# Softmax attention with float32 q and k in 32-row slots instead of stacked bf16 parts

## The chip, the cores and the metric

The kernel runs on one core of a Trainium2 chip. The time is the device time of one execution in microseconds. Five engines work side by side, each through its own list of instructions in order: PE (matrix products, with PEld for its weight loads), DVE (vector work), ACT (activations and copies out of PSUM), POOL and SP, which here only issues DMAs. They wait for each other by semaphores.

## The reference

For each of 8 inputs (750 tokens of 192 channels) the best 525 tokens are kept in order of a score. On them comes a linear attention with 64 random features for each of 12 heads (pass A here), and then a routed block (pass B), cut here to what the change touches:

```
h = einsum('becd,fd->becf', xg, w1) + b1        # dispatched back to tokens
x_mlp, x_qkv = h[..., :768], h[..., 768:]
q, k, v = x_qkv as (12 heads, 525 tokens, 16)
attn   = softmax(einsum('bhqd,bhkd->bhqk', q, k) * 16 ** -0.5)
x_attn = einsum('bhqk,bhkd->bhqd', attn, v)
x_mlp  = gelu(x_mlp)
o = concat([x_mlp, x_attn]) @ w2 + b2           # gated and added to x
```

## The kernel before

A setup ranks the tokens of all inputs and scatters them in order to DRAM. Then rounds follow. A full round holds pass C of one input (load and layer norm), pass A of the next older one and pass B of the one before it. Seven of the rounds hold both A and B; one last round holds B alone. Each pass is written for each engine as a generator that yields due times. The function `weave` merges the generators of an engine by these times (`AT` for pass A, `EARLY`, `PRE + step` and `ATT` for pass B) into one fixed list, so each engine executes A's and B's instructions in a written order. A barrier ends the round.

Pass B on PE: two transposes give yT; four projections give Q and K (`project`, 96 rows each), two more give V. ACT and DVE cut Q and K into three bf16 parts each (high, middle, low; POOL makes the low one). SP moves the parts to DRAM and back (`away`, `back`) so that for each head 7 blocks of 16 rows stand under each other in `sa` and `sk` (112 rows). One bf16 product over 112 rows then stands for a float32 product over 16. Meanwhile PE makes the MLP part (`pass_h`: g0 to g3 before step 0, g4 and g5 within the steps). Step 0 waits on `stack_b` until all 14 blocks have landed.

The attention of an input is 60 steps, one for a head and a tile of 105 tokens. `first` (L769) makes the scores of a step, 105 tokens against two halves of 263 (262) tokens, each half in a PSUM bank of its own. DVE takes each half's maximum (L1273). After 20 steps `maxima` negates the maxima of four heads and cuts them into three bf16 parts, `first_rows` (L781) transposes these, DVE copies them out, and SP writes them as three more rows under `sa`. OFF = 29 steps later `second` (L794) makes the transposed scores with the maximum taken off, ACT raises e to them (L984) into pT, and `weigh` (L808) multiplies four heads' pT with V, four 32-column tiles of the array beside each other, and adds up the denominators.

PSUM has 8 banks of 512 float32. Banks 0 to 3 belong to `first` and `second` during the steps (`attention_banks`): `first` uses two of them in turn (four between steps 7 and 26), `second` the two others, and all four after step 63. Pass A's products use banks 6 and 7, `weigh` banks 4 and 5. A matmul waits on `s1_free` or `s2_free` until the reader of its bank is done (`bank_free`, L440).

## Time and profile before

| | us |
|---|---|
| median of 3 runs (lowest, highest) | 2002.27 (1997.75, 2013.02) |
| span of the profiled execution | 2015.4 |
| PE busy | 1413.1 (70%) |
| DVE busy | 1048.1 (52%) |
| ACT busy | 603.2 (30%) |
| mean granted TensorE clock | 0.763 |

The profile is one execution; its span is 0.7% above the median. No engine is busy all the time, so the shares of the whole span do not tell what bounds the kernel: one has to look at a round. A steady round is the stretch from 504 to 726 us; the last round, which holds pass B alone, begins at 1834 us. In the rows, times are counted from the start of the span, and a clock of 1.00 is 2.4 GHz, 0.50 is 1.2 GHz.

### The profile page before, as it was taken

How to read it: one execution, taken by the hardware profiler on the slowest of the kernel's cores; microseconds unless marked ns; L12 is line 12 of the kernel's file. 1: busy time of each engine (PE TensorE's matmuls, PEld its weight loads, DVE VectorE, ACT ScalarE, POOL GpSimd, SP SyncE). 2: the span in 40 equal slices, each digit the busy share in tenths (PEclk: the TensorE clock that was granted, in tenths of full speed). 3: DMA queues.
4: the chain of work that ended last, by engine and by line, in shares of the span. 5: the costliest groups of instructions: out<-in, count | busy, mean ns of one | idle time of the engine just before them, and what ended most of it. 6: DMA issues, size and time to landing. Idle time of an engine off the chain costs nothing. (4 is left out here: it accounts for less than half of the span.)

```text
span 2015.4 us, 25766 instructions
## 1 busy us (share of the span) xinstructions
PE 1413.1 (70%) x9552; PEld 960.6 (48%) x9552; DVE 1048.1 (52%) x3123; ACT 603.2 (30%) x1497; POOL 424.6 (21%) x283
## 2 busy tenths in 40 slices
PE   0005636798768876897859877897769876883697
PEld 0004425555545554655635556555545654553445
DVE  3742083555635662656536663566355563666181
ACT  0001203153314512253314512351315431450244
POOL 4751322211203121301203120401212120310000
PEclk9996557589676977598756977598758966697779
DMA  3615009000640019001730027001910065000500
GB/s 118 162 57 82 9 27 151 11 2 27 102 76 3 28 35 144 2 8 37 113 50 2 27 58 121 2 10 36 141 22 1 27 95 82 3 9 19 81 1 10
DMA packets 84339, 100.32 MB, mean 50 GB/s; under 512 B 12561, under 2 KB 77693, under 8 KB 83366
## 3 DMA queue, kind: packets, MB, share of 16 engines
q1 hardware_dynamic: 78298, 89.16, 25.5%
q0 software_dynamic: 4608, 4.66, 0.8%
q10 hardware_dynamic: 1300, 4.70, 0.6%
q8 instruction: 86, 1.41, 0.3%
q14 instruction: 47, 0.39, 0.1%
HBM read 70.21 MB, written 27.32 MB: 48 GB/s over the span
## 5 line engine op out<-in xcount | busy, mean ns | idle before, releaser
L1273 DVE TENSOR_REDUCE mxh<-ps 105x1 f32<-105x263 f32 x960 | 357.4, 423 | 348.8 <-PE ps L769 343.1
L769 PE MATMUL ps<-sk,sa 112*105 112x263 bf16 x960 | 296.8, 391 | 131.8 <-DMA sk<-part_d 106.6
L984 ACT ACTIVATE pT<-ps 105x263 f32<-105x263 f32 x960 | 306.5, 397 | 195.2 <-PE ps L794 193.0
L769 PEld LDWEIGHTS ps<-sk,sa 112*105 112x105 bf16 x960 | 135.7, 161 | 275.9 <-issue 147.8
L794 PE MATMUL ps<-sa,sk 115*105 115x263 bf16 x960 | 231.0, 316 | 12.4 <-ACT pT L984 6.8
L621 PE MATMUL ps<-yT_nd,w_s 96*128 96x263 f32 (+3 forms) x640 | 205.7, 487 | 19.7 <-ACT gT_w L885 14.9
L1238 DVE SCALAR_TENSOR_TENSOR unread<-fk_nd,pr,tie 105x525 bf16<-105x525 f32 x160 | 180.3, 1194 | 18.8 <-issue 17.4
L611 PE MATMUL ps<-ident,xn 105*96 105x105 f32 x160 | 27.0, 329 | 210.5 <-PEq L1317 177.1
L621 PEld LDWEIGHTS ps<-yT_nd,w_s 96*128 96x128 f32 (+3 forms) x640 | 143.1, 231 | 64.3 <-issue 21.1
L794 PEld LDWEIGHTS ps<-sa,sk 115*105 115x105 bf16 x960 | 124.1, 137 | 89.1 <-ACT pT L984 77.8
L808 PE MATMUL ps<-pT,va 105*32 105x263 f32 x1920 | 141.2, 414 | 5.2 <-ACT pT L984 5.2
L1138 DVE TENSOR_REDUCE top<-ps 105x12 f32<-105x768 f32 x80 | 76.3, 955 | 119.8 <-PE ps L646 118.4
L611 PEld LDWEIGHTS ps<-ident,xn 105*96 105x96 f32 x160 | 20.8, 166 | 217.7 <-issue 207.4
L1011 POOL TENSOR_TENSOR rstd<-var_e,neg_half 105x5 f32<-105x5 f32 x24 | 28.9, 1203 | 440.6 <-DVE var_e L1105 440.5
L646 PE MATMUL ps<-proj_k,pk 112*105 112x64 bf16 (+1 forms) x960 | 96.2, 271 | 33.5 <-DMA pk<-sh_row 29.9
L646 PEld LDWEIGHTS ps<-proj_k,pk 112*105 112x105 bf16 (+1 forms) x960 | 96.9, 204 | 44.0 <-DMA pk<-sh_row 32.1
L1028 POOL TENSOR_SCALAR fk_nd<-fk_nd 105x768 f32<-105x768 f32 x40 | 85.5, 2137 | 120.1 <-ACT fk_nd L885 119.2
L865 PE MATMUL ps<-w2h_s,gT_w 128*105 128x192 f32 x480 | 94.3, 351 | 8.5 <-ACT sa L885 8.5
L1019 POOL TENSOR_TENSOR work<-work 96x526 bf16<-96x526 f32 x32 | 62.1, 1941 | 159.7 <-ACT work L918 159.7
L885 ACT ACTIVATE gT_w<-ps 128x526 f32<-128x526 f32 x48 | 27.5, 609 | 227.5 <-PE ps L621 227.4
L865 PEld LDWEIGHTS ps<-w2h_s,gT_w 128*105 128x105 f32 x480 | 85.8, 187 | 11.1 <-ACT sa L885 9.9
L885 ACT ACTIVATE fk_nd<-ps 105x768 f32<-105x768 f32 (+1 forms) x64 | 47.0, 735 | 134.4 <-PE ps L646 107.7
(155 smaller groups left out, 1816.9 us busy)
## 6 DMA issues: line engine op xcount, KB each, us to landing
pq<-part_d SPq DMA_DIRECT2D x56, 197.2 KB, 6.6
pk<-part_d SPq DMA_DIRECT2D x56, 197.2 KB, 8.5
sa<-part_d SPq DMA_DIRECT2D x56, 197.2 KB, 6.5
sk<-part_d SPq DMA_DIRECT2D x56, 197.2 KB, 7.7
part_d<-work SPq DMA_DIRECT2D x48, 197.2 KB, 6.2
fk_nd<-prob_row SPq DMA_DIRECT2D x8, 861.3 KB, 5.2
part_d<-gT_w SPq DMA_DIRECT2D x24, 197.2 KB, 5.9
part_d<-pT SPq DMA_DIRECT2D x24, 197.2 KB, 8.6
```

The costliest lines, as they stand in the source:

```text
L621: ins = pe.matmul(ps[0:m, k + i, 0:W2C], w[0:kk, g, c0:c0 + m], src[0:kk, g, W2C * i:W2C * (i + 1)], start=(g == 0), stop=(g == 1))
L646: ins = pe.matmul(ps[0:TP, k + h // 8, M * (h % 8):M * (h % 8 + 1)], src[0:depth, h, cols(t)], proj_k[0:depth, :], start=True, stop=True)
L769: pe.matmul(ps[0:TP, a_bank["s1", item], 0:n], sa[0:SK, h, cols(t)], sk[0:SK, h, W2C * half:W2C * half + n], start=True, stop=True).then_i ...
L794: pe.matmul(ps[0:TP, a_bank["s2", 2 * i + half], 0:W2C], sk[:, h, cols(t)], sa[:, h, W2C * half:W2C * (half + 1)], start=True, stop=True). ...
L808: ins = pe.matmul(ps[32 * j:32 * (j + 1), PV_BANK + half, 0:W2C], va[:, t, GH * g + j, :], pT[:, n % 2, j, W2C * half:W2C * (half + 1)], s ...
L865: pe.matmul(ps[0:TP, k, 0:C], gT[:, f, cols(t)], w2h_s[:, f, :], start=(f == 0), stop=False)
L885: takes(act.activation(dst, src, func, scale=scale), name)
L984: act.activation(pT[:, n % 2, i % GH, W2C * half:W2C * (half + 1)], ps[0:TP, a_bank["s2", 2 * i + half], 0:W2C], ACT.Exp, scale=DH ** -0.5 ...
L1028: pool.tensor_scalar(fk[:, t, :], fk[:, t, :], 1e-4, None, ALU.add).then_inc(q["eps_k"], 1)
L1138: takes(dve.tensor_reduce(top[:, i, t, :], wide(f"{pre}{t}").rearrange("p (h m) -> p h m", m=M), AX.X, ALU.max), f"{pre}{t}")
L1238: go(dve.scalar_tensor_tensor(out=place().bitcast(BF16)[:, 0:K], in0=prow[:, :, e], scalar=pr[:, 2, t, e:e + 1], in1=tie[:, t, :], op0=ALU ...
L1273: dve.tensor_reduce(mxh[:, h, t, half:half + 1], ps[0:TP, a_bank["s1", item], 0:W2C - half], AX.X, ALU.max).then_inc(q["s1_free"], 1)
```

## The change

Q and K stay float32. The weights of their projections are spread so that each head has a slot of 32 rows (16 used), four heads to 128 rows: three projections for Q and three for K, of 128 rows each. ACT copies each out of PSUM once, into `qs` and `ks`; for K the copy adds a bias that is one in row 16 of a slot. No parts, no trip to DRAM, no stacks.

`first` and `second` are float32 products over 16 (17) rows, each in a quarter of the array's rows. A step holds two heads of a tile (30 steps), and the two heads' products of one half go to two neighbouring banks under one semaphore. DVE reduces and ACT exponentiates both banks with one instruction of 2 x 263. The bank pair (0, 1) serves `first` and (2, 3) serves `second`; `first` has both pairs in steps 4 to 11 and `second` after step 31. So where both run, each has one pair only. The two interleave by halves. `maxima` is one reduction into `neg`; `first_rows` transposes it (five float32 transposes), and DVE adds the result to `qs`, where the slots' row 16 receives minus the maximum.

On PE, in the middle of the steps, between two `weigh`, stands before (ps is PSUM, what is behind the arrow are the operands, `[waits ...]` the semaphore that the instruction needs):

```order
L808 MATMUL ps<-pT,va 32x263 [waits q_s2_free]
L808 MATMUL ps<-pT,va 32x263 x7
L769 MATMUL ps<-sk,sa 105x263 [waits q_s1_free]
L769 MATMUL ps<-sk,sa 105x262 [waits q_s1_free]
L794 MATMUL ps<-sa,sk 105x263 [waits q_s2_free] x2
```

and now (L770 is `first`, L795 `second`, L809 `weigh`):

```order
L809 MATMUL ps<-pT,va 32x263 [waits q_s2_free]
L809 MATMUL ps<-pT,va 32x263 x7
L770 MATMUL ps<-ks,qs 105x263 [waits q_s1_free]
L770 MATMUL ps<-ks,qs 105x263
L795 MATMUL ps<-qs,ks 105x263 [waits q_s2_free]
L795 MATMUL ps<-qs,ks 105x263
L770 MATMUL ps<-ks,qs 105x262 [waits q_s1_free]
L770 MATMUL ps<-ks,qs 105x262
L795 MATMUL ps<-qs,ks 105x263 [waits q_s2_free]
```

Before, each half of a head waits for its own bank; now two heads wait together, and the second half of a step waits for the reader of the first.

On PE, from the projections of Q and K to the first scores, stands before (proj_k,pq are pass A's features, w_s the weights of V and of the MLP):

```order
L621 MATMUL ps<-yT_nd,w_s 96x263 x16
L646 MATMUL ps<-proj_k,pq 105x64 x12
L631 MATMUL ps<-w_s,yT_nd 105x192 x8
L631 MATMUL ps<-w_s,yT_nd 105x192 x2
L621 MATMUL ps<-yT_nd,w_s 128x263 x8
L621 MATMUL ps<-yT_nd,w_s 128x263 x4
L769 MATMUL ps<-sk,sa 105x263
```

and now:

```order
L621 MATMUL ps<-yT_nd,w_qk 128x263 x16
L646 MATMUL ps<-proj_k,pq 105x64 x12
L621 MATMUL ps<-yT_nd,w_qk 128x263 x4
L631 MATMUL ps<-w_s,yT_nd 105x192 x10
L621 MATMUL ps<-yT_nd,w_s 128x263 x4
L621 MATMUL ps<-yT_nd,w_s 128x263 x12
L770 MATMUL ps<-ks,qs 105x263 x2
L770 MATMUL ps<-ks,qs 105x262 x2
```

Two more projections of four matmuls stand ahead of the first scores, and the wait for the stacks is gone. (Pass A's five groups of features stand between these rows in both.)

The diff, cut to its core:

```diff
-EARLY_B = ["yT", "yT4", "Q0", "Q1", "K0", "K1", "V", "V4"]
+QK_B = ["Q0", "Q1", "Q2", "K0", "K1", "K2"]
+EARLY_B = ["yT", "yT4"] + QK_B + ["V", "V4"]
...
-NS = 20 * NG
-OFF = 29
-PV_LAG = 3
-ROWS_AT = (22, 46, 63)
+ND = 10 * NG
+OFF = 13
+PV_LAG = 1
+ROWS_AT = (11, 21, 31)
+STEP = 2
...
-    for step in range(NS + OFF):
-        for _ in range(2 * (step < NS) + (step in ROWS_AT)):
-            item("s1", range(4) if HIDDEN_END <= step < OFF - 2 else range(2))
-        if step >= OFF:
-            for _ in range(2):
-                item("s2", range(4) if step > ROWS_AT[-1] else range(2, 4))
+    for step in range(ND + OFF):
+        for half in range(2):
+            if step < ND:
+                item("s1", (0, 2) if HIDDEN_END <= step < OFF - 1 else (0,))
+            if step >= OFF:
+                item("s2", (0, 2) if step > ROWS_AT[-1] else (2,))
+        if step in ROWS_AT:
+            item("s1", (0,))
...
+def heads_of(i):
+
+    return i // 10, 2 * (i % 2), i % 10 // 2
...
+                    act.wait_ge(s["w_in"], 16 * LOADS)
+                    act.wait_ge(s["zeros"], 1)
+                    for k in range(2):
+                        act.activation(w_qk[0:CH + k, k, :].rearrange("p (h r) -> p h r", r=32)[:, :, 0:DH],
+                                       qk_in[0:CH + k, k, :].rearrange("p (h d) -> p h d", d=DH),
+                                       ACT.Copy).then_inc(s["slots"], 1)
...
-        sa = sb("sa", [SK + NPART, H, KP], BF16)
-        sk = sb("sk", [SK + NPART, H, KP], BF16)
+        qs = sb("qs", [128, NG, KP])
+        ks = sb("ks", [128, NG, KP])
...
-                        yield EARLY + 4
-                        away(2, 0, "hi_b", 2)
-                        away(2, 1, "mid_b", 2)
-                        if d is not None:
-
-                            sp.wait_ge(q["stored"], 16)
-                        back(2, 0)
...
-                        for g in range(NG):
-                            yield PRE + ROWS_AT[g]
-
-                            sp.wait_ge(q["s1_free"], rows_item(g) + 1)
-                            for k in range(NPART):
-                                sp.dma_start(sa[SK + k:SK + k + 1, GH * g:GH * (g + 1), :],
-                                             rows[GH * k:GH * (k + 1), g, :]).then_inc(q["neg_in"], 16)
...
-                    def first(i):
+                    def first(i, half):
 
                         nonlocal item
-                        h, t = GH * (i // 20) + i % GH, i % 20 // GH
-                        for half in range(2):
-                            bank_free(pe, a_before["s1", item])
-                            n = W2C - half
-                            pe.matmul(ps[0:TP, a_bank["s1", item], 0:n], sa[0:SK, h, cols(t)],
-                                      sk[0:SK, h, W2C * half:W2C * half + n],
-                                      start=True, stop=True).then_inc(q["s1_ready"], 1)
-                            item += 1
+                        g, j, t = heads_of(i)
+                        bank_free(pe, a_before["s1", item])
+                        n = W2C - half
+                        for k in range(2):
+                            rows = slice(32 * (j + k), 32 * (j + k) + DH)
+                            ins = pe.matmul(ps[0:TP, a_bank["s1", item] + k, 0:n], qs[rows, g, cols(t)],
+                                            ks[rows, g, W2C * half:W2C * half + n], start=True, stop=True)
+                        ins.then_inc(q["s1_ready"], 1)
+                        item += 1
...
-                                neg_p[:, g, t, :, :].rearrange("p k h -> p (k h)"), ident_b[0:TP, 0:TP])
+                        pe.wait_ge(q["neg_set"], g + 1)
+                        for t in range(TT):
+                            k = a_bank["s1", item] + t // (TT - 1)
+                            ins = pe.transpose(ps[:, k, cols(t % (TT - 1))], neg[:, t, :], ident[0:TP, 0:TP])
...
-                    def second(i):
-
-                        h, t = GH * (i // 20) + i % GH, i % 20 // GH
-                        if i % 20 == 0:
-                            pe.wait_ge(q["neg_in"], 16 * NPART * (i // 20 + 1))
-                        for half in range(2):
-                            bank_free(pe, a_before["s2", 2 * i + half])
-                            pe.matmul(ps[0:TP, a_bank["s2", 2 * i + half], 0:W2C], sk[:, h, cols(t)],
-                                      sa[:, h, W2C * half:W2C * (half + 1)],
-                                      start=True, stop=True).then_inc(q["s2_ready"], 1)
+                    def second(i, half):
+
+                        g, j, t = heads_of(i)
+                        if i % 10 == 0 and half == 0:
+                            pe.wait_ge(q["s1_free"], rows_item(g) + 1)
+                        bank_free(pe, a_before["s2", 2 * i + half])
+                        for k in range(2):
+                            rows = slice(32 * (j + k), 32 * (j + k) + DH + 1)
+                            ins = pe.matmul(ps[0:TP, a_bank["s2", 2 * i + half] + k, 0:W2C], ks[rows, g, cols(t)],
+                                            qs[rows, g, W2C * half:W2C * (half + 1)], start=True, stop=True)
+                        ins.then_inc(q["s2_ready"], 1)
 
                     def weigh(n):
 
                         g, t = n // TT, n % TT
-                        pe.wait_ge(q["s2_free"], 2 * GH * (n + 1))
+                        pe.wait_ge(q["s2_free"], GH * (n + 1))
...
-                                project(f"{pre}{g}", w1_s, HID + C * i + CH * g, CH, yT, 1)
+                        for i, name in enumerate(QK_B):
+                            yield EARLY + 2 + i
+                            project(name, w_qk, 128 * i, 128, yT, 1)
...
-                                pe.wait_ge(q["stack_b"], 16 * BLOCKS * 2)
+                                taken_all(pe, QK_B)
...
+                            i = step - OFF
+                            for half in range(2):
+                                if step < ND:
+                                    first(step, half)
+                                if 0 <= i < ND:
+                                    second(i, half)
...
+                        for i, name in enumerate(QK_B):
+                            yield EARLY + 2 + i
+                            filled(act, name)
+                            if i < NG:
+                                takes(act.activation(split2(qs[:, i, :]), halves(name, 128), ACT.Copy), name)
+                            else:
+                                takes(act.activation(split2(ks[:, i - NG, :]), halves(name, 128), ACT.Identity,
+                                                     bias=one_at[:, 0:1]), name)
...
-                                act.activation(pT[:, n % 2, i % GH, W2C * half:W2C * (half + 1)],
-                                               ps[0:TP, a_bank["s2", 2 * i + half], 0:W2C],
+                                k = a_bank["s2", 2 * i + half]
+                                act.activation(pT[:, n % 2, j:j + 2, W2C * half:W2C * (half + 1)],
+                                               ps[0:TP, k:k + 2, 0:W2C],
...
-                                for sem_ in away_sem[2]:
-                                    act.wait_ge(sem_, 16)
-                                act.wait_ge(q["lo_b"], 4)
...
+                        dve.tensor_reduce(neg[:, :, :].rearrange("p t (j r) -> p t j r", r=32)[:, :, :, DH],
+                                          mxh[:, GH * g:GH * (g + 1), :, :].rearrange("p h t a -> p t h a"),
+                                          AX.X, ALU.max, negate=True).then_inc(q["neg_set"], 1)
...
-                                    dve.tensor_reduce(mxh[:, h, t, half:half + 1],
-                                                      ps[0:TP, a_bank["s1", item], 0:W2C - half],
+                                    k = a_bank["s1", item]
+                                    dve.tensor_reduce(mxh[:, GH * g + j:GH * g + j + 2, t, half],
+                                                      ps[0:TP, k:k + 2, 0:W2C - half],
...
+                                for n, c in ((4, slice(0, 4 * TP)), (1, slice(4 * TP, K))):
+                                    ins = dve.tensor_tensor(qs[:, g, c], ps[:, k + (n == 1), 0:n * TP], qs[:, g, c],
+                                                            ALU.add)
+                                ins.then_inc(q["s1_free"], 1)
```

## Rows read from the trace of the kernel before

**Rows 1.** Windows, full round: us, busy PE, PEld, DVE, ACT, POOL, clock, DMA share, GB/s.

```profile
568.00:580.70 12.70, 0.03 (x1) 0.00 (x0) 0.00 (x0) 0.61 (x1) 0.00 (x0) 0.64 0.90 132
580.70:624.90 44.20, 36.22 (x211) 26.47 (x212) 28.27 (x78) 7.77 (x10) 11.33 (x7) 0.54 0.01 3
624.90:672.30 47.40, 43.85 (x402) 24.08 (x401) 27.53 (x78) 25.55 (x70) 9.02 (x6) 0.81 0.01 2
672.30:700.85 28.55, 26.09 (x225) 14.60 (x226) 18.67 (x90) 19.78 (x64) 5.71 (x4) 1.00 0.06 16
```

**Rows 2.** Windows of the last round, pass B alone.

```profile
1869.90:1900.60 30.70, 14.19 (x68) 11.54 (x67) 2.11 (x3) 8.10 (x14) 4.29 (x4) 0.81 0.94 132
1900.60:1930.50 29.90, 26.64 (x80) 14.36 (x80) 21.50 (x64) 2.50 (x3) 0.00 (x0) 0.56 0.00 1
1930.50:1966.30 35.80, 34.11 (x242) 17.95 (x243) 26.17 (x74) 21.14 (x63) 0.00 (x0) 0.91 0.01 1
1966.30:1990.40 24.10, 21.49 (x191) 9.98 (x191) 0.56 (x2) 17.95 (x60) 0.00 (x0) 1.00 0.01 3
```

**Rows 3.** Timeline of PE: start, us, line, records, [idle before <- what ended it].

```profile
557.06 3.81 PE L621 MATMUL ps<-yT_nd,w_s 96*128 96x263 f32 x16
...
565.98 2.05 PE L621 MATMUL ps<-yT_nd,w_s 96*128 96x263 f32 x8 [2.10 <-ACT gT_w L885]
580.75 0.65 PE L769 MATMUL ps<-sk,sa 112*105 112x263 bf16 x2 [12.72 <-DMA sk<-part_d]
```

**Rows 4.** Timeline of PE in the last round, at the first scores.

```profile
1900.60 0.66 PE L769 MATMUL ps<-sk,sa 112*105 112x263 bf16 x2 [15.61 <-DMA sk<-part_d]
```

**Rows 5.** Timeline of PE: weigh at either clock, at the end of the steps two in a row.

```profile
635.54 1.98 PE L808 MATMUL ps<-pT,va 105*32 105x263 f32 x16
...
683.52 1.10 PE L808 MATMUL ps<-pT,va 105*32 105x263 f32 x16
...
686.43 1.10 PE L808 MATMUL ps<-pT,va 105*32 105x263 f32 x16
```

**Rows 6.** Groups by line and shape, DVE and ACT: count, busy us, mean ns.

```profile
L1273 DVE TENSOR_REDUCE mxh<-ps 105x1 f32<-105x263 f32 x480 | 205.1, 427 | 348.8 <-PE ps L769 343.1
...
L1138 DVE TENSOR_REDUCE top<-ps 105x12 f32<-105x768 f32 x80 | 76.3, 955 | 119.8 <-PE ps L646 118.4
...
L885 ACT ACTIVATE work<-ps 128x526 f32<-128x526 f32 x48 | 29.2, 609 | 20.7 <-PE ps L709 16.8
```

**Rows 7.** The chain of waits, last round: start, us, what.

```profile
1901.56 0.48 PE ps L769
1902.06 0.44 DVE mxh L1273
1902.55 0.80 PE ps L769 x2
```

**Rows 8.** Groups of PE by line within 580.7 to 624.9 us.

```profile
L646 PE MATMUL ps<-proj_k,pk 112*105 112x64 bf16 (+1 forms) x120 | 11.9, 269 | 3.3 <-DMA pk<-sh_row 3.3
L621 PE MATMUL ps<-yT_nd,w_s 96*128 96x263 f32 (+1 forms) x16 | 7.1, 622 | 0.0
```

**Rows 9.** Timeline of PE, last round: two weighs in a row while both score products run.

```profile
1937.45 1.10 PE L808 MATMUL ps<-pT,va 105*32 105x263 f32 x16
...
1941.94 1.10 PE L808 MATMUL ps<-pT,va 105*32 105x263 f32 x16
```

**Rows 10.** Windows by the clock's level, one full round and the last round.

```profile
599.10:643.20 44.10, 37.26 (x210) 22.36 (x210) 26.99 (x82) 16.95 (x35) 19.92 (x11) 0.50 0.01 3
...
1916.60:1930.50 13.90, 12.21 (x40) 5.77 (x40) 13.47 (x43) 0.00 (x0) 0.00 (x0) 0.50 0.00 1
...
1937.10:1966.30 29.20, 27.51 (x217) 13.63 (x216) 21.16 (x61) 17.18 (x52) 0.00 (x0) 1.00 0.00 1
```

**Rows 11.** Timeline of DVE in the first round.

```profile
134.46 5.32 DVE L1308 MEMSET sk<- 19x6312 bf16 x1 [17.53 <-issue]
```

**Rows 12.** Timeline of POOL in the setup.

```profile
40.63 1.52 POOL L345 DMA_INDIRECT sorted_x<-xs,target  x1 [24.63 <-issue]
```

More of the change, by code:

```diff
@@ L329, in _ @@
                                             base=0, pattern=[[-1, 128]], channel_multiplier=1))
-                    link(pool.tensor_copy(ident_b[:, :], ident[:, :]))
+                    pool.memset(w_qk[:, :, :], 0.0).then_inc(s["zeros"], 1)
+                    pool.tensor_copy(ident_b[:, :], ident[:, :]).then_inc(s["ident"], 1)
                     link(pool.memset(head_of[:, :, :], 1.0))
@@ L405, in tower @@
         ssT = pT[0:64, 1, 3, :]
-        part_b = [w.bitcast(BF16).rearrange("p (k g c) -> p k g c", k=NPART, g=2) for w in (
-            gT_w[0:CH, 2 * KP:5 * KP], pT[0:CH, 1, 0:3, :].rearrange("p a c -> p (a c)"))]
         mxh = sb("mxh", [TP, H, TT, 2])
-        neg = sb("neg", [TP, 2, TT, GH])
-        neg_p = sb("neg_p", [TP, NG, TT, NPART, GH], BF16)
-        rows = sb("rows", [NPART * GH, NG, KP], BF16)
-        late = sa[0:TP, :, :].rearrange("p h c -> p (h c)").bitcast(F32)
+        neg = sb("neg", [TP, TT, 128])
+        late = sb("late", [TP, TT * C + 2 * KP])
         atb = late[:, 0:TT * C].rearrange("p (t c) -> p t c", t=TT)
@@ L420, in tower @@
                  "stack_k top top_all shift_parts shift_in eps_k eps_q u y gamma beta logits exps prob "
[L421 removed]
+                 "prob_out prob_in ym chain kept ones neg_set s1_ready "
                  "s1_free s2_ready s2_free p_used pv_free res stored").split()
         q = {n: sem("q_" + n) for n in names}
[L424 to L425 removed]
+        away_sem = [[sem(f"q_away{i}{k}") for k in range(NPART)] for i in range(2)]
+        split = part
         ready = [sem(f"q_ps_ready{i}") for i in range(len(FIRST_BANK))]
@@ L505, in back @@
                         sp.wait_ge(away_sem[i][part], 16)
-                        dst, order = ((pq, PART_A), (pk, PART_A), (sa, PART_A), (sk, PART_B))[i]
-                        for r, k in enumerate(order):
+                        dst = (pq, pk)[i]
+                        for r, k in enumerate(PART_A):
                             if k == part:
@@ L831, in pass_b @@
-                        for step in range(NS + OFF + PV_LAG + 1):
-                            yield PRE + step
+                            yield EARLY + 8 + i
+                            project_rows(name, w1_s, HID, yT, 1)
+                        for step in range(ND + OFF + PV_LAG + 1):
+                            yield PRE + STEP * step
                             if step == 0:
                                 taken(pe, "g1")
-                                pe.wait_ge(q["stack_b"], 16 * BLOCKS * 2)
+                                taken_all(pe, QK_B)
@@ L836, in pass_b @@
                             if step == HIDDEN_END:
                                 taken(pe, HIDDEN[-1])
-                            if step < NS:
-                                first(step)
+                            i = step - OFF
[4 more added lines that the diff above has]
+                                    second(i, half)
                             if step in ROWS_AT:
@@ L841, in pass_b @@
                                 first_rows(ROWS_AT.index(step))
-                            i = step - OFF
-                            if 0 <= i < NS:
-                                second(i)
-                            n = i - PV_LAG - GH + 1
-                            if n >= 0 and n % GH == 0:
-                                weigh(n // GH)
+                            n = i - PV_LAG - 1
+                            if n >= 0 and n % 2 == 0:
+                                weigh(n // 2)
@@ L1063, in pass_c @@
                             pool.memset(sh_row[:, :], 0.0).then_inc(q["constant_p"], 1)
-                            pool.memset(rows[:, :, :], 0.0).then_inc(q["constant_p"], 1)
+                            pool.memset(neg[:, :, :], 0.0).then_inc(q["constant_p"], 1)
                             pool.wait_ge(q["constant_p"], 4)
@@ L1281, in pass_b @@
                                 dve.wait_ge(q["s1_ready"], item + 1)
-                                dve.tensor_copy(
-                                    rows[:, g, 0:K].rearrange("p (t c) -> p t c", t=TT),
-                                    ps[0:NPART * GH, a_bank["s1", item], :].bitcast(BF16)[:, 0:106 * TT].rearrange(
-                                        "p (t c) -> p t c", t=TT)[:, :, 0:TP]).then_inc(q["s1_free"], 1)
-                                item += 1
+                                k = a_bank["s1", item]
+                                for n, c in ((4, slice(0, 4 * TP)), (1, slice(4 * TP, K))):
+                                    ins = dve.tensor_tensor(qs[:, g, c], ps[:, k + (n == 1), 0:n * TP], qs[:, g, c],
+                                                            ALU.add)
+                                ins.then_inc(q["s1_free"], 1)
+                                item += 1
+                            if step % 10 == 9 and step < ND:
+                                maxima(step // 10)
+                        if d is not None:
+                            yield ATT
+                            dve.wait_ge(q["stored"], 16)
                         for t in range(TT):
```

112 lines of the change are left out of this document (33 added, 79 removed).

## The prediction, made before the changed kernel ran

> **What bounds the kernel now.** I read the windows of one full round first, since the shares of the whole span mix stages. The reader is to see in [rows 1] that pass B has four stretches after its projections: 12.7 us in which PE does nothing, 44.2 us in which `first` runs beside pass A's features (I call it S1), 47.4 us in which `first` and `second` run together (S2), and 28.55 us of `second` and `weigh` alone (S3). [rows 2] shows the same four in the last round, where no pass A is in the way: 30.7 us with 14.19 of PE, then 29.9, 35.8 and 24.1.
>
> Then the timeline says why PE stands still. [rows 3] and [rows 4] show it waiting for the last stack to come back from DRAM, 12.72 us in the full round and 15.61 in the last; ahead of that it waits 2.10 us for ACT, which waits for the parts to leave `gT_w` before it writes there. In S1 to S3 no engine is full by the windows; what ends the waits there is the hand-over of PSUM banks between PE and DVE or ACT. [rows 9] gives the pace of S2 without pass A: 4.49 us from one `weigh` to the next, for four steps. [rows 5] gives that of S3: 2.91 us (686.43 less 683.52).
>
> Last, the clock. [rows 10]: from 599 to 643 us the granted clock is 0.50, although PE works 37.26 of 44.10 us there. In the last round it is 0.50 while `first` alone runs (1916.6 to 1930.5) and 1.00 once `second` fills the pauses and `weigh` comes in (from 1937.1).
>
> **Durations.** All prices come from these rows.
> - One wave. A `weigh` is 16 records, four column tiles beside each other, so four waves in a row. It takes 1.98 us at 1.2 GHz and 1.10 at 2.4 [rows 5]. The difference, 0.88, is four times 0.22: a wave takes 0.44 or 0.22 us, and a tail of 0.22 comes on top. A float32 matmul is two waves.
> - A pair of heads. No row shows row tiles. I take them to run beside each other as the column tiles do: two waves and the tail, 0.66 us at 2.4 GHz and 1.10 at 1.2. The upper bound is two matmuls one behind the other, 1.10 and 1.98.
> - A maximum over 2 x 263. Between 263 elements (427 ns) and 768 (955 ns) [rows 6], by a straight line, 0.70 us.
> - An exponential over 2 x 263: as a copy of 526, 0.61 us [rows 6].
> - Hand-over. PE to DVE 0.02 us, DVE to PE 0.05 [rows 7].
>
> **The change part by part.**
>
> *Before step 0.* The stack wait and ACT's wait go: 12.72 + 2.10 = 14.8 us. Two projections come, 16 records as those of 3.81 us [rows 3]. Net -11.0 us. The four subtractions on DVE, the eight copies on ACT and POOL's work go too, but lay beside PE; so did the B part of SP's queue, behind A's own DMAs, and A's order there stays. The new copies of Q and K (0.61 us each) lie beside projections of 1.9 us. In the last round 15.61 us of waiting goes and 3.8 comes: -11.8.
>
> *The loop of one bank pair.* In S2 `first` has banks 0 and 1 alone, so the next half starts when DVE is done with this one: 0.66 + 0.02 + 0.70 + 0.05 = 1.43 us at 2.4 GHz, 1.10 + 0.77 = 1.87 at 1.2. ACT's loop, 0.66 + 0.61 and hand-overs, is shorter and runs beside it, on the other two row tiles. A step of two heads is two halves. Before, one bank filled while DVE read the other.
>
> *S1 (13 steps of two heads).* Ten halves with one pair (steps 0 to 3 and 12): 18.7 us at 1.2 GHz. Sixteen halves with two pairs, where PE's two waves (0.88) are longer than DVE's 0.70: 14.1. Pass A's features and the MLP's two products, 11.9 + 7.1 = 19.0 [rows 8]; five pieces of them fill the 0.99 us (1.87 less 0.88) that PE waits behind a half: -5.0. Of A's wait for its own DMA (3.3 in [rows 8]) I leave 2, since the halves between are longer. Sum 48.8. At 2.4 GHz it is 14.3 + 11.5 + about 0.6 of the 19.0 - 5 + 6 (shorter halves cover less of that DMA) = 38. The first is nearer to the clock of 0.54 that S1 has now [rows 1]; I take 48, against 44.2: +3.8. Last round: 18.7 + 14.1 + 7.1 - 3 = 37 at 1.2 GHz, I take 36 against 29.9: +6.1.
>
> *S2 (17 steps).* At 1.2 GHz 34 halves are 63.6 us. A `weigh` behind a second half ends 0.88 + 1.98 us after that half began, 0.99 past the 1.87; eight of them, 7.9. What pass A adds I take from before: 47.4 less 31 steps at 4.49 for four, 12.6. Sum 84.1: +36.7 us. At 2.4 GHz: 48.6 + 8 x 0.11 + 12.6 = 62.1: +14.7. Which clock? S2 before rose to 1.00 only when PE's pauses were filled [rows 10]; now PE streams two pairs at once and then waits 0.99 us in each half, so I take 1.2 GHz. Last round 71.5 against 35.8.
>
> *S3 (13 steps, 6.5 groups).* After a `weigh` the first pair takes 0.66, its exponential ends at 1.31, the second's at 1.92; the fourth pair streams from 1.97 to 2.41, then `weigh`: 3.5 us at 2.4 GHz against 2.91. PE is dense, so the clock should be up. 6.5 x 3.5 + 7.4 (what lies beside the 7.25 groups before) = 30.2: +1.7 us. At 1.2 GHz a group is 4 x 0.88 + 1.98 = 5.5.
>
> *The rest.* `maxima` loses four small operations and gains DVE's addition (about a maximum's 0.7 us), both three times a round, in S1 and S2 beside A's work: nothing, 2 us a round if each hits the loop. The new wait of step 13 for that addition has two steps of cover. Setup: the memset of `sk`, 5.32 us on DVE [rows 11], goes; I take -3, between 0 and -5.3. The zeros for the weights fall into the 24.63 us that POOL stands idle ahead of its first scatter [rows 12].
>
> **Sum.** A full round: -11.0 + 3.8 + 36.7 + 1.7 = +31.2; seven make +218. Last round: -11.8 + 6.1 + 35.7 + 1.7 = +31.7. Setup -3. Together +247 on the profiled 2015.4 us, so 2262; the median lies 0.65% under that execution, which gives **2248 us**.
>
> **A rule weighed.** My row tiles scale like the column tiles of [rows 5]. The Trainium skill, TensorE: Matmul & The Clock Gate, Part 3, Measured speedup vs the span model, gives 3.07 times for four row tiles, less than the four that I use; by it 3.52 us of columns at 1.2 GHz would take 1.15 us and not 0.88, the half 0.27 longer, and the sum 73 us more, 2320. No row here shows a row tile, so the sum stays by the rows.
>
> **The rivals.**
> 1. *The clock stays up* (2.4 GHz through S1 and S2). For it: PE comes to step 0 without the idle stretch of 12.7 us. Against it: the single pair in steps 0 to 3 and 12, and PE at 0.50 in S1 now while busier. Per round -11.0 - 6.2 + 14.7 + 1.7 = -0.8; the last round about 0 (-11.8 - 3.4 + 13.7 + 1.7); setup -3: 1994 us, no change. Chance 0.11.
> 2. *Faster.* The same, and pass A's 12.6 us in S2 fall into PE's waits of 0.99 us, 34 in S2, so that only 4 are left: -8.6 more in seven rounds, 1934 us. It decides when S2 takes less than 53 us. For it: the waits are there. Against it: most of A's pieces wait for ACT or DVE themselves. Chance 0.09.
> 3. *The clock swings* in S2: half of it at either level, 73 us, 11 less per round: 2160. Chance 0.10. The Trainium skill, the same page, A second HAM failure mode: psum-queue depth-cycling, describes this: short pauses at PSUM banks let the clock swing between its levels. In [rows 10] it did not swing for 44 us.
> 4. *S3 at 1.2 GHz too*: 6.5 x 2.0 = 13 us more in eight rounds, 2350. For it: no row shows what the clock does under row tiles. Against it: PE has hardly a pause there. Chance 0.08.
> 5. *The tiles do not run beside each other*, so the change does not do what it says: a half takes four waves at 2.4 GHz, 0.88 + 0.22 + 0.77 = 1.87 us, as in the forecast, S3 4.6 a group: 2304. Chance 0.07.
>
> The forecast itself has 0.55.
>
> **Range and chances.** 2030 to 2350 us: it takes in the forecast with S1 at either bound (-10 to +1 a round) and A's share of S2 between 5 and 20 us, rivals 4 and 5, and rival 3 down to the lower of both bounds (2160 less some 130); it leaves out rivals 1 and 2, together 0.20. A measurement here tells about 1% from no change. Faster 0.10, the same 0.09, slower 0.81.
>
> **What would show it.** In the profile after: the wait of PE for DRAM ahead of step 0 gone and step 0 about 11 us earlier; maxima of 0.70 us, half as many; two L770 starting within 0.05 us and ending together; from one maximum to the next 1.87 us in S2 with the clock at 0.50; S2 near 84 us. The forecast is wrong if the clock stays at 1.00 in S2, if a maximum over two banks takes much less than 0.70, or if the halves follow each other faster than DVE and PE in turn allow.

## The result, and the profile after

The changed kernel takes **2599.0 us** (median of 4 runs, 2595.4 to 2602.3), the kernel before 2007.6 on the same chip (4 runs). The ratio is 1.294 (1.289 to 1.300). Forecast was 2248 us, 2030 to 2350: the sign is right, the loss more than twice the size. The profiled executions span 2600.5 and 2015.4 us, +585, where the forecast's terms sum to +247.

Windows of one full round after, with the columns of [rows 1] and the same bounds (first product of `first`, first of `second`, last of `first`, last of `weigh`). The first line is the end of the projections, the last what follows up to the next round's step 0:

```profile
1518.30:1530.19 11.89, 11.89 (x81) 10.44 (x79) 2.87 (x3) 4.54 (x8) 0.00 (x0) 1.00 0.00 0
1530.19:1586.90 56.71, 48.41 (x257) 29.78 (x256) 25.66 (x42) 8.00 (x11) 11.12 (x6) 0.52 0.01 2
1586.90:1681.30 94.40, 70.29 (x584) 30.17 (x584) 27.84 (x48) 27.39 (x46) 9.24 (x6) 0.55 0.02 5
1681.30:1735.50 54.20, 50.02 (x261) 23.66 (x257) 16.67 (x86) 17.09 (x29) 6.59 (x4) 0.50 0.06 17
1735.50:1827.50 92.00, 71.88 (x358) 60.24 (x358) 44.48 (x114) 20.81 (x40) 11.58 (x6) 0.77 0.33 54
```

The 12.7 us without PE ahead of step 0 are gone: PE is busy through the whole first line and comes to step 0 at 2.4 GHz. What is lost is lost behind it. Look at the last stretch, S3, beside that of [rows 1]: PE is busy 0.92 of it now (50.02 of 54.20 us) and was 0.91 before. But the clock is 0.50 and was 1.00.

Means over the seven full rounds (first and last line: over the six spans between their steps 0), from the starts and ends of those products in both timelines, in us:

| stretch | before | after | difference | forecast |
|---|---|---|---|---|
| end of `weigh` to step 0 | 101.1 | 90.8 | -10.3 | -11.0 |
| S1, `first` alone | 44.5 | 56.4 | +11.9 | +3.8 |
| S2, both products | 48.1 | 94.8 | +46.7 | +36.7 |
| S3, `second` and `weigh` | 28.5 | 54.1 | +25.6 | +1.7 |
| round | 222.2 | 296.2 | +74.0 | +31.2 |

In the last round the three stretches grow by 78.3 us (forecast 43.5), and step 0 of the first round comes 14.6 us earlier (forecast 14).

The timeline of PE in S2 after; several lines stand for one half, since four tiles run at once:

```profile
1596.93 0.77 PE L770 MATMUL ps<-ks,qs 16*105 16x262 f32 x2 [0.79 <-DVE mxh L1248]
1596.95 0.77 PE L795 MATMUL ps<-qs,ks 17*105 17x263 f32 x2
1597.50 0.64 PE L770 MATMUL ps<-ks,qs 16*105 16x262 f32 x2
1597.51 0.65 PE L795 MATMUL ps<-qs,ks 17*105 17x263 f32 x2
1598.09 1.98 PE L809 MATMUL ps<-pT,va 105*32 105x263 f32 x16
...
1605.69 0.77 PE L770 MATMUL ps<-ks,qs 16*105 16x263 f32 x2
...
1607.71 0.77 PE L770 MATMUL ps<-ks,qs 16*105 16x262 f32 x2 [0.80 <-DVE mxh L1248]
```

The tiles do run beside each other: both heads of `first` and both of `second` start within 0.02 us and end together 1.23 us later (1596.93 to 1598.16). From 1605.69 to 1607.71 a half takes 2.02 us, 0.8 of which PE waits for the maximum.

The same timeline in S3, which answers to [rows 5]:

```profile
1717.08 1.98 PE L809 MATMUL ps<-pT,va 105*32 105x263 f32 x16
1718.99 4.00 PE L795 MATMUL ps<-qs,ks 17*105 17x263 f32 x16
1722.92 1.98 PE L809 MATMUL ps<-pT,va 105*32 105x263 f32 x16
```

There is no gap, and every product has the duration of 1.2 GHz: 5.84 us from one `weigh` to the next, where it was 2.91.

Groups by line after (count | busy us, mean ns | idle ahead, what ended it), which answer to [rows 6]:

```profile
L770 PE MATMUL ps<-ks,qs 16*105 16x262 f32 (+1 forms) x1920 | 530.1, 666 | 174.1 <-DVE mxh L1248 173.2
L1248 DVE TENSOR_REDUCE mxh<-ps 105x2 f32<-105x526 f32 x480 | 338.3, 706 | 731.8 <-PE ps L770 731.7
...
L986 ACT ACTIVATE pT<-ps 105x526 f32<-105x526 f32 x480 | 293.0, 610 | 705.3 <-PE ps L795 704.4
```

A maximum over two banks takes 706 ns and an exp 610 (forecast 700 and 610). The misses lie elsewhere.

### The profile page after: what moved, and what is told of

It is laid out like the page before. It is cut to its first block and busy times, and to the rows that moved or that the text cites. A ratio compares the mean times of both kernels' runs of the same rounds, so it can differ in the third digit from the quotient of the medians.

```text
span 2600.5 us, 28287 instructions
## 1 busy us (share of the span) xinstructions
PE 1926.7 (74%) x11600; PEld 1144.4 (44%) x11600; DVE 992.3 (38%) x2539; ACT 588.4 (23%) x1003; POOL 386.7 (15%) x252
## 5 line engine op out<-in xcount | busy, mean ns | idle before, releaser
L770 PE MATMUL ps<-ks,qs 16*105 16x262 f32 (+1 forms) x1920 | 530.1, 666 | 174.1 <-DVE mxh L1248 173.2
L1248 DVE TENSOR_REDUCE mxh<-ps 105x2 f32<-105x526 f32 x480 | 338.3, 706 | 731.8 <-PE ps L770 731.7
L795 PE MATMUL ps<-qs,ks 17*105 17x263 f32 x1920 | 531.3, 675 | 17.0 <-ACT pT L986 17.0
L986 ACT ACTIVATE pT<-ps 105x526 f32<-105x526 f32 x480 | 293.0, 610 | 705.3 <-PE ps L795 704.4
L770 PEld LDWEIGHTS ps<-ks,qs 16*105 16x105 f32 x1920 | 203.4, 261 | 431.7 <-DVE mxh L1248 366.5
L795 PEld LDWEIGHTS ps<-qs,ks 17*105 17x105 f32 x1920 | 211.1, 266 | 132.5 <-ACT pT L986 72.4
L809 PE MATMUL ps<-pT,va 105*32 105x263 f32 x1920 | 237.0, 643 | 26.8 <-ACT yT_nd L957 21.1
L809 PEld LDWEIGHTS ps<-pT,va 105*32 105x32 f32 x1920 | 72.7, 158 | 162.3 <-issue 94.8
L621 PE MATMUL ps<-yT_nd,w_s 97*128 97x263 f32 (+1 forms) x384 | 122.8, 481 | 0.3 <-ACT va L901 0.3
L1025 POOL TENSOR_SCALAR fk_nd<-fk_nd 105x768 f32<-105x768 f32 x40 | 85.5, 2137 | 211.5 <-ACT fk_nd L886 211.2
L621 PE MATMUL ps<-yT_nd,w_qk 97*128 97x263 f32 (+1 forms) x384 | 111.0, 452 | 4.8 <-issue 3.2
L621 PEld LDWEIGHTS ps<-yT_nd,w_s 97*128 97x128 f32 (+1 forms) x384 | 87.7, 236 | 29.3 <-issue 11.3
```

The source lines that it names most:

```text
L621: ins = pe.matmul(ps[0:m, k + i, 0:W2C], w[0:kk, g, c0:c0 + m], src[0:kk, g, W2C * i:W2C * (i + 1)], start=(g == 0), stop=(g == 1))
L770: ins = pe.matmul(ps[0:TP, a_bank["s1", item] + k, 0:n], qs[rows, g, cols(t)], ks[rows, g, W2C * half:W2C * half + n], start=True, stop=True)
L795: ins = pe.matmul(ps[0:TP, a_bank["s2", 2 * i + half] + k, 0:W2C], ks[rows, g, cols(t)], qs[rows, g, W2C * half:W2C * (half + 1)], start=T ...
L809: ins = pe.matmul(ps[32 * j:32 * (j + 1), PV_BANK + half, 0:W2C], va[:, t, GH * g + j, :], pT[:, n % 2, j, W2C * half:W2C * (half + 1)], s ...
L986: act.activation(pT[:, n % 2, j:j + 2, W2C * half:W2C * (half + 1)], ps[0:TP, k:k + 2, 0:W2C], ACT.Exp, scale=DH ** -0.5).then_inc(q["s2_f ...
L1025: pool.tensor_scalar(fk[:, t, :], fk[:, t, :], 1e-4, None, ALU.add).then_inc(q["eps_k"], 1)
```

## The experiments

Three theories for the loss. **Theory 1**: the row tiles keep the clock at 1.2 GHz because they use few rows of the array. **Theory 2**: float32's passes are the cost (a float32 product of 263 columns keeps PE for two waves of 0.44 us at 1.2 GHz, a bf16 one for a single wave of 0.22, so I speak of four passes and of one). **Theory 3**: the loop over one pair of banks is. The rival of the first is that PE's pauses keep the clock down. Each kernel is one run beside runs of the kernel before on the same chip; only where an interval is given there are several. Ratios are to those runs; the changed kernel's is 1.294.

### More rows in a tile

```diff
-rows = slice(32 * (j + k), 32 * (j + k) + DH)       # first: 16 rows
+rows = slice(32 * (j + k), 32 * (j + k) + 32)       # second likewise
```

> Each 32-row slot is read whole (32 rows a tile in place of 16 or 17; the added rows hold zeros, so nothing else changes). Theory 1, the granted clock is low because the row tiles keep too few rows of the array busy even where PE is dense: twice the rows could lift it in the stage where `second` runs alone, 54.1 us now to about 34, in all about 2600 - 8 x 20 = 2440 us. Rival, the clock is low because of PE's pauses at one bank pair: no change, 2600 us within 0.5%, that stage still 54.1 us at 0.50.

Measured: 2575.6 us, ratio 1.288. S3 stayed at 54.1 us and 0.50. In S2 two rounds of seven took 87.8 us and one 85.5, the others 94.5; in one of them (87.8) the clock was 0.66; there four tiles of 32 rows cover all 128. So 64 rows in a dense stretch do not lift the clock, 128 rows in four tiles with pauses of 0.8 us between them do it only for a part of S2, and the test does not yet part the theories.

### All rows, one product behind the other

```diff
-rows = slice(32 * (j + k), 32 * (j + k) + DH)
+rows = slice(0, 128)                                # second likewise
```

> Both score products read all 128 rows of q and k (each sums the four heads of its group, so the scores are not the reference's); the banks, halves, columns and order stay. The two products of a half now go one behind the other. Theory 1, few rows keep the clock down: it rises to 2.4 GHz where PE is dense, a product is 0.44 us (4 x 263 columns at the rate of the 192-column products of the last stage), a pair 0.88; the last stage 26 x 0.9 + 7 x 1.1 = 31 us instead of 54.1, the stage of both products 34 x 1.77 + 8 x 1.1 + A about 78 instead of 94.4, in all about 2270 us. Rival, rows do not matter and the clock stays at 1.2 GHz: a pair 1.76 us, the last stage 26 x 1.76 + 7 x 2 = 60 us, both products 34 x 3.5 + 30 = 150 us, in all about 3080 us.

Measured: 2387.6 us, ratio 1.194, with twice the passes on PE's path. Windows, S1 to S3:

```profile
1414.70:1462.60 47.90, 39.09 (x259) 28.27 (x258) 25.27 (x42) 8.38 (x11) 11.79 (x7) 0.96 0.01 2
1462.60:1553.50 90.90, 83.75 (x575) 54.24 (x574) 27.90 (x48) 26.85 (x45) 8.57 (x6) 0.98 0.02 5
1553.50:1596.00 42.50, 38.38 (x261) 23.73 (x259) 16.66 (x86) 17.06 (x29) 6.60 (x4) 1.00 0.07 22
```

The clock is up in all three. A pair takes 0.97 us and not 0.88, so S2 (90.9 against 78) and S3 (42.5 against 31) are longer than expected and the whole is 118 us above the 2270; the sign speaks for theory 1. S3 is as dense as after the change (0.90), at twice the clock. What this leaves open is that the stretches ahead are denser too, so PE enters S3 warm.

### Whole-array filler beside the row tiles

```diff
+pe.matmul(ps[:, PV_BANK, 264:392], ident[:, :], ident[:, :],   # behind second(i, half) in most steps
+          start=False, stop=False)
```

> The row tiles stay; behind each half's score products, from the third double step of `second` on, PE runs one more product of the whole array that nobody reads (128 rows, 128 columns, float32: about 0.22 us at 2.4 GHz, 0.43 at 1.2), except in the two double steps between two groups of heads. Theory 1, a clock that wants the array used: it rises in both stages, half a double step of the middle stage goes from 2.01 to about 1.5 us, the last stage from 54.1 to about 40 (26 x (0.77 + 0.22) + 7 x 1.1 + what stays cold), in all about 2600 - 8 x 25 = 2400 us. Rival, few rows are not the reason or so little filler does not lift it: the middle stage hides the filler in its 0.8 us pauses (94.4 stays), the last one grows by up to 21 x 0.43 = 9 us, in all 2600 to 2670 us.

Measured: 2770.8 us, ratio 1.386, above both sums expected. A filler takes 0.80 us at 1.2 GHz and the next pair starts 0.78 us behind it (I expected 0.43), and it lifts nothing: S2 102.2 and S3 68.9 us, clock 0.52 in both (in two rounds of seven 93.3 at 0.61 and 70.4 at 0.50). The timeline of PE at the start of S3 shows more than the sum does:

```profile
1768.46 5.15 PE L631 MATMUL ps<-wo_s,xT 96*105 96x192 f32 x16
1773.55 0.69 PE L795 MATMUL ps<-qs,ks 17*105 17x263 f32 x4
1774.17 0.49 PE L801 MATMUL ps<-ident 128*128 128x128 f32 x2
1774.95 0.69 PE L795 MATMUL ps<-qs,ks 17*105 17x263 f32 x4 [0.29 <-ACT pT L992]
...
1776.35 1.01 PE L795 MATMUL ps<-qs,ks 17*105 17x263 f32 x4 [0.29 <-ACT pT L992]
1777.29 0.80 PE L801 MATMUL ps<-ident 128*128 128x128 f32 x2
1778.07 1.21 PE L795 MATMUL ps<-qs,ks 17*105 17x263 f32 x4
```

Behind a product of 96 rows the clock is up: the pair at 1773.55 takes 0.69 us. Then the tiles follow, PE has two pauses of 0.29 us, and by 1778.07 a pair takes 1.21 and stays there. So a warm entry does not last, and PE busy for 66.97 of the stretch's 68.85 us does not bring it back.

### One bank at a time

```diff
-dve.tensor_reduce(mxh[:, GH * g + j:GH * g + j + 2, t, half],
-                  ps[0:TP, k:k + 2, 0:W2C - half],
-                  AX.X, ALU.max).then_inc(q["s1_free"], 1)
+for k in range(2):                                   # exp, and PE's waits for a bank, likewise
+    dve.wait_ge(q["s1_ready"], 2 * item + k + 1)
+    dve.tensor_reduce(mxh[:, GH * g + j + k, t, half:half + 1],
+                      ps[0:TP, a_bank["s1", item] + k, 0:W2C - half],
+                      AX.X, ALU.max).then_inc(q["s1_free"], 1)
```

> Row tiles, clock and order stay as they are; VectorE's maximum and ScalarE's exp are each cut into two, one a bank, and PE waits for each bank by itself, so that a bank is reduced while the other is filled. Theory 3, the one bank pair makes a chain PE, VectorE, PE of 2.01 us a half: the chain becomes about 1.2 + 0.43 + 0.05 = 1.7 us, 34 halves x 0.3 = 10 us less in the stage of both products and about 4 in the one before, in all about 2490 us. Rival (the clock alone is the loss, and tiles that no longer start together give back what the shorter chain gains): 2600 us within 1%.

Measured: 2582.1 us, ratio 1.292 (expected 2490): nothing. Timeline of PE in S2, one line for each wave of a head or a pair:

```profile
1578.26 1.10 PE L770 MATMUL ps<-ks,qs 16*105 16x262 f32 x2 [0.25 <-DVE mxh L1248]
1578.60 0.77 PE L795 MATMUL ps<-qs,ks 17*105 17x263 f32 x2
...
1579.74 0.65 PE L709 MATMUL ps<-pq,proj_k 115*64 115x263 bf16 x4
1580.32 0.77 PE L770 MATMUL ps<-ks,qs 16*105 16x263 f32 x2
...
1582.05 0.76 PE L770 MATMUL ps<-ks,qs 16*105 16x262 f32 x1 [0.25 <-DVE mxh L1248]
```

The chain is as short as expected: 1.73 us (1580.32 to 1582.05). But a half with a feature of pass A in it (L709) still takes 2.06, and the tiles of a half start 0.34 us apart. PE is busy 83.5 of 97.8 us in this S2 where it was 70.3 of 94.4. So in S2 as a whole the shorter loop gains nothing: the pauses that it removes had held A's work. In the last round, where there is no pass A, S1 and S2 are 3.7 and 4.2 us shorter. Theory 3 falls as a main cause.

### The same pauses and passes, with tiles of 64 rows and 128 in use

```diff
+if i < OFF:                  # first;  second: if i + OFF >= ND
+    rows = slice(64 * k, 64 * k + 64)
```

> In the two stages where one score product runs alone (the 13 double steps of `first` before `second` begins, and the 13 of `second` after `first` ends), the two tiles of a pair read rows 0 to 63 and 64 to 127 (each sums two heads, so those scores are not the reference's): still two tiles beside each other, the same columns, passes, pauses and waits, but 128 rows used in place of 32 or 34. The middle stage stays. Theory 1, rows in use decide the clock: the last stage, dense, goes from 54.1 us at 0.50 to about 26 x 0.77 + 7 x 1.1 + 4 = 33 us at 1.00; the first from 56.7 to about 48. In all about 2600 - 8 x (20 + 8) = 2375 us. Rival, the clock is decided by pauses or by what went before (the last stage starts cold and stays cold): no change, 2600 us within 1%, the last stage 54 us.

Measured: 2384.3 us, ratio 1.184 (expected 2375). Windows, S1 to S3:

```profile
1412.17:1457.23 45.06, 33.70 (x257) 20.48 (x259) 24.82 (x42) 8.30 (x11) 11.12 (x6) 0.81 0.01 2
1457.23:1554.49 97.26, 73.16 (x585) 31.40 (x589) 27.84 (x48) 27.04 (x46) 9.24 (x6) 0.52 0.02 5
1554.49:1590.50 36.01, 30.39 (x260) 16.27 (x257) 17.87 (x86) 15.83 (x29) 6.60 (x4) 0.92 0.08 20
```

and PE in the S3 of another round, the one that began coldest (41.8 us):

```profile
2101.21 1.21 PE L799 MATMUL ps<-qs,ks 64*105 64x263 f32 x4 [0.71 <-ACT pT L990]
2102.35 1.14 PE L785 MATMUL ps<-ident,neg 105*128 105x105 f32 x5
2103.42 1.98 PE L813 MATMUL ps<-pT,va 105*32 105x263 f32 x16
...
2106.87 3.56 PE L799 MATMUL ps<-qs,ks 64*105 64x263 f32 x16
2110.36 1.10 PE L813 MATMUL ps<-pT,va 105*32 105x263 f32 x16
...
2112.79 1.19 PE L799 MATMUL ps<-qs,ks 64*105 64x263 f32 x8 [0.27 <-ACT pT L990]
2115.28 1.10 PE L813 MATMUL ps<-pT,va 105*32 105x263 f32 x16 [1.30 <-ACT yT_nd L961]
...
2118.84 1.10 PE L813 MATMUL ps<-pT,va 105*32 105x263 f32 x16
```

This one decides for S3. S2 is as it was, at 0.52, so S3 starts cold: at 2101.21 a pair takes 1.21 us, as after the change. But once PE runs without a pause the clock rises, within the pairs at 2106.87, and it stays up through pauses of 0.27 and 1.30 us. After the change the same sequence with 17 rows never rose, and PE is even *less* busy here (0.84 of S3) than there (0.92).

In the other six rounds the clock rises earlier, in `wo`'s products of 96 rows (pass A's, L631 in the timeline of the filler), ahead of the tiles, and stays up as well. After the change these products did not lift it in any round, and why they do here is not shown. The kernel of the section before has the counterpart: in two of its rounds `wo` lifts the clock too, and behind it come tiles of 17 rows. The windows from the rise on, of that kernel (two lines) and of this one:

```profile
1089.20:1092.60 3.40, 2.73 (x15) 1.59 (x14) 1.15 (x4) 1.34 (x4) 0.00 (x0) 1.00 0.00 0
1092.60:1135.40 42.80, 40.91 (x217) 20.57 (x216) 14.59 (x80) 16.96 (x51) 6.60 (x4) 0.50 0.08 22
1560.20:1590.49 30.29, 24.68 (x231) 12.08 (x229) 16.97 (x84) 15.22 (x28) 6.60 (x4) 1.00 0.09 23
```

With 17 rows the clock falls back at 1092.6 and stays down, with PE busy 0.96; with 64-row tiles it stays up, with PE busy 0.81. So from a cold start and from a warm one it is the taller tiles, not density and not the way in, that give S3 its clock. S1 fell from 56.4 to between 45.0 and 48.8 us in six of the seven rounds (55.5 in the other).

### 64-row tiles in S2 too, then with one bank at a time

```diff
-rows = slice(32 * (j + k), ...)
+rows = slice(64 * k, 64 * k + 64)        # first and second, all double steps
```

> As the kernel with 64-row tiles in the outer stages, but in the middle stage too, so there `first` and `second` no longer share the array: a half's four products are two pairs one behind the other, and the pause at VectorE's maximum is filled by `second`. Theory 1: the clock rises there too; half a double step is 0.77 + 0.71 + 0.05, about 1.5 us instead of 2.01, the stage about 34 x 1.5 + 8 x 1.1 + 12 = 72 instead of 94.4 us, in all about 2600 - 8 x (20 + 8 + 22) = 2200 us. Rival (the clock stays at 1.2 GHz in pauses): a half is 1.20 + 0.71 + 0.1 or 2 x 1.2, 2.4 us, the stage about 108 us, in all 2480 to 2700 us.

> 64-row tiles in all stages and each bank reduced by itself. With the clock up, PE is the bound of the middle stage only if the chain is not: chain a half 0.77 + 0.43 + 0.05 = 1.25 us, PE 2 x 0.7 = 1.4 us a half. Theory 3 with the clock gone as a cause (the pair chain costs 0.1 to 0.25 us a half once the clock is up): 5 us less in that stage than with 64-row tiles alone, about 40 us less in all. Rival (with one bank at a time the tiles of a pair no longer start together and PE loses what the chain gains): no less, or more, than 64-row tiles alone.

Measured: 2227.9 us, ratio 1.107 (expected 2200), and 2189.3, 1.088. S2 with 64-row tiles, with its timeline:

```profile
1395.95:1468.50 72.55, 58.05 (x577) 31.68 (x575) 27.93 (x48) 26.98 (x45) 8.75 (x6) 0.97 0.02 4
```

```profile
1414.77 0.69 PE L770 MATMUL ps<-ks,qs 64*105 64x263 f32 x4
...
1416.27 0.69 PE L770 MATMUL ps<-ks,qs 64*105 64x262 f32 x4 [0.37 <-DVE mxh L1248]
```

The clock is up and a half takes 1.50 us, as expected. S1 has two lengths here: 46 us in two of the seven rounds and 52 to 56 in the others (one of these at 0.58). In that stretch 128 rows alone do not settle the clock. Its pauses may be the reason, but no run shows it. The shorter bank loop on top took 2 us from S2 (69.3 to 70.7), less than half of the 5 expected, and 39 us in all. That this is the expected 40 is in part luck: S3, of which nothing was expected, gave as much as S2 (33.7 us in the mean in place of 36.1).

### What the rows hold

The kernel of 64-row tiles in S1 and S3, with zeros as the weights of `second` in S3; the rows that stream against them still hold Q:

```diff
-ks[rows, g, cols(t)]
+none[rows, :] if i + OFF >= ND else ks[rows, g, cols(t)]    # none: zeros
```

> As the kernel with 64-row tiles in the outer stages, but in the last stage the weights of `second` are all zeros (the scores of those double steps are left out): 128 rows are read and every product is zero. If what counts is how many rows an instruction uses, whatever they hold: last stage 36 us at 0.9 or more, 2385 us within 1.5%. Rival, what the rows hold counts (nothing switches in a zero product): the last stage is back at 54 us and 0.50, in all about 2384 + 8 x 18 = 2530 us.

Measured: 2398.1 us, ratio 1.188 against 1.184. S3 is 36.0 us in four of seven rounds and 42 in the other three, those that began cold as the one shown above; in one at 36.0 the clock is 0.92. Rows count with zeros for weights as well; zeros in the streamed rows were not tried.

### One pass in place of four

```diff
-qs = sb("qs", [128, NG, KP])
+qs = sb("qs", [128, NG, KP], BF16)       # ks likewise
```

> The changed kernel with q and k held in bf16 (one pass of the columns in place of float32's four, so the scores are coarser); tiles, rows, pairs of banks and order stay. Theory 2 for what the clock leaves over (the four passes are what the pair loop and the pair itself cost): a pair at 1.2 GHz about 0.35 us, a half 0.35 + 0.71 + 0.05 = 1.1 us in place of 2.01; middle stage 34 x 1.1 + 8 x 2 + 12 = 66 us, last stage bound by the exps, 26 x 0.7 + 7 x 2 + 5 = 37 us, first stage 45; in all about 2600 - 8 x (28 + 17 + 11) = 2150 us, with the clock still near 0.5 in these stages. Rival, the loop over one pair of banks is most of what is left (PE, VectorE, PE in turn): a half stays above 1.6 us and the whole above 2400 us.

Measured: 2213.3 us, ratio 1.097 (expected 2150). A half takes 1.27 us in S2 (expected 1.1), where it took 2.02. Windows, S1 to S3:

```profile
1335.99:1381.86 45.87, 31.07 (x205) 21.37 (x205) 24.64 (x42) 8.05 (x11) 10.62 (x6) 0.52 0.01 2
1381.86:1454.64 72.78, 48.42 (x449) 22.14 (x453) 27.65 (x48) 26.83 (x46) 9.73 (x7) 0.52 0.01 2
1454.64:1494.35 39.71, 32.64 (x209) 14.85 (x205) 17.16 (x86) 15.85 (x29) 6.61 (x4) 0.54 0.10 31
```

The clock stays at 1.2 GHz, with the same rows in use, and yet 386 us go. Three passes fewer give as much as the 64-row tiles do (371 us). The two are not a sum: passes are what the slow clock stretches.

### The wait filled instead of removed

The last one is the kernel *before*, with pass A's features of k and two parts of the hidden layer placed ahead of step 0:

```diff
-HIDDEN_AT = {name: PRE + (-4, -3, -2, -1, 2, 5)[i] ...}
+HIDDEN_AT = {name: PRE + (-4, -3, -2, -1, -0.2, -0.1)[i] ...}
-"top": 24, "shift": 28, ... "mk0": 21, "mk1": 22, "mk2": 23, "mk3": 23, "mk4": 24,
+"top": 19, "shift": 24, ... "mk0": 17.3, "mk1": 17.4, "mk2": 17.5, "mk3": 17.6, "mk4": 17.7,
```

> The kernel before (bf16 stacks, its own banks), with PE's 12.7 us wait for the stacks at step 0 filled: pass A's five features of k (1.25 us each at 1.2 GHz) and the last two parts of the hidden layer (3.7 us each) are placed ahead of step 0, 13.7 us of PE's work. If the wait that the change removes is worth its length: the stage of `first` alone, 44 us, loses 8 to 12 us, in all 2000 - 8 x 10 = about 1920 us, without any change of the scores. Rival: that stage is bound by VectorE's maxima and the chain through the shift's transfer, not by PE's work, and the wait is not filled but moved: 2000 us within 1%.

Measured: **1915.8 us** (4 runs, 1906.2 to 1920.7) against 2013.0 (7 runs); ratio 0.949 (0.945 to 0.954). It beats both kernels. Windows of its S1 to S3, and PE ahead of step 0:

```profile
1192.18:1222.52 30.34, 26.21 (x136) 16.47 (x134) 23.67 (x73) 7.16 (x9) 11.30 (x7) 0.50 0.01 3
1222.52:1271.16 48.64, 45.08 (x414) 25.26 (x412) 27.67 (x79) 25.75 (x71) 9.05 (x6) 0.81 0.01 1
1271.16:1299.66 28.50, 26.06 (x231) 13.91 (x229) 18.60 (x90) 19.58 (x64) 6.59 (x4) 1.00 0.06 16
```

```profile
1183.96 3.85 PE L621 MATMUL ps<-yT_nd,w_s 96*128 96x263 f32 x8
1188.51 3.88 PE L621 MATMUL ps<-yT_nd,w_s 96*128 96x263 f32 x8 [0.70 <-ACT gT_w L885]
1192.18 0.65 PE L769 MATMUL ps<-sk,sa 112*105 112x263 bf16 x2
```

The 12.72 us pause of [rows 3] is gone without a change of the products. S1 falls from 44.5 to 30.2 us (mean of seven rounds), and S2 and S3 stay: a round is 13 us shorter (222.2 to 209.0). The wait that the change removes was worth about its length, and was to be had for the price of moving work.

## Why the forecast had the sign right and the size wrong

Of the 42.8 us a round that the forecast missed, S3 has 23.9, S2 10.0 and S1 8.1. The sign was not luck: S2's loop, from which it was forecast, costs more than the wait was worth.

- **Before step 0: right.** -11.0 forecast, -10.3 measured.
- **Durations of DVE and ACT, and that the tiles share the array: right.** The rule that was weighed, 3.07 times for four row tiles (the Trainium skill, TensorE: Matmul & The Clock Gate, Part 3, Measured speedup vs the span model), came nearer than the sum by rows: by it four tiles take 1.15 us where the sum had 0.88, and they took 1.16 up to the next product (1596.93 to 1598.09). But two alone take 1.14 (1584.84 to 1585.98), so it is not the number of tiles that costs here; no run has one tile alone, so the factor itself is not shown.
- **S3: the step that failed.** "PE is dense, so the clock should be up." PE is dense (0.92), and the clock is at 0.50 in all of S3. The forecast took the clock from PE's busy share because in [rows 10] it rose when pauses were filled; but what filled them there had 105 to 115 rows. With the tiles' rows raised to 128 and nothing else changed in it, S3 is 36.0 us in six of seven rounds and its groups follow each other in 3.56 (2115.28 to 2118.84), as the 3.5 of the forecast; of the remaining 6 us its cold start has about 2.3 (two rounds of the kernel with 64-row tiles throughout, at 1.00 all along, take 33.7). Rival 4 had this at 5.5 us a group and a chance of 0.08; it was 5.84, and 24 us a round in place of its 13, because what lies beside the groups, left at 7.4 us, took 16 (54.1 less 6.5 groups of 5.84).
- **S2: mechanism right, size off.** The loop of PE, DVE and PE is there, at 0.50 (0.55 in the window above) as assumed. A half takes 2.02 us and not 1.87, most of it because the first of its two waves takes 0.77 us and the second 0.65, and the forecast priced both alike (0.66 with the tail). 34 halves give 68.7 us against 63.6. Pass A's part was carried over at 12.6 us and came to about 18 (94.8 - 68.7 - 7.9), at 1.2 GHz where it had been mostly at 2.4. Rival 3, the swing, and the section it cites (the Trainium skill, same page, A second HAM failure mode: psum-queue depth-cycling) hold for short spells only: 0.55 is a tenth of the stretch at 2.4 GHz, and the longest spell begins in A's products of 105 rows (1639.88 to 1642.56).
- **S1: mis-sized.** The forecast's terms hold 41.9 us of PE's work (26 halves of 0.88 and 19.0) and 6.9 of waits; PE is busy 48.4 of 56.7 us and waits 8.3. A half with two pairs takes 1.02 us (6.12 for six) and one behind a wait 1.14 (1584.84 to 1585.98), where both stood at 0.88, and the transposes of the maxima (1.14 us at 1580.71) stood at nothing.

Whether the kernel would be slower even with the clock up everywhere (rival 1 had 1994) is not tried: the 64-row tiles do not keep S1 warm in all rounds, and in S2 their two pairs run one behind the other. With S2 and most of S3 warm it is 2189 to 2228 us, still above before. So nearly two thirds of the 591 us between the medians go with tiles of 64 rows (371). What the rest consists of was not parted: the bank loop has 39 us of it, S1 is cold in some rounds, and the passes were taken away at the slow clock only.

## What to carry to other kernels

Before you trade a full-height product for row tiles, count the rows that are in use at once: in S3 of this kernel tiles of 17 or 32 rows, two at a time, ran at half the clock with PE busy 0.92, and two tiles of 64 rows came to the full clock with PE busy 0.84. Rows are not the whole condition: four tiles of 32 rows with pauses of 0.8 us left S2 at 0.57 in most rounds, and S1 of the kernel before, with products of 112 rows, stood at 0.54 [rows 1]. A busy share from the profile is read beside the granted clock, never in its place. And a wait for a transfer is first tried with other work moved into it: that alone gave 5% here, while its removal with another product cost 29%.
